# Two attentions: the second group's lead units move into a first step with its own table

### Which function is being tuned?

```python
x = x + L0_attn(layernorm(x))   # 16 heads of 8
x = x + L0_ffn(layernorm(x))    # shared expert and top 2 of 8
x = x + L1_attn(layernorm(x))   # 16 heads of 64, keys and values from a latent of 32
x = x + L1_ffn(layernorm(x))    # shared expert and top 8 of 16
# an attention, per batch and head:
scores = einsum('bhqd,bhkd->bhqk', q, k) * scale
scores = where(causal, -inf, scores)
out = einsum('bhqk,bhkd->bhqd', softmax(scores), v)
```

### Which lines change?

The first group's units alone now stand ahead of the first step. The lead units of the second group become the first of 58 (32 in the second layer) units of that step, which has a table of its own (`opening`). The second group's operands and values are loaded after the projection's sixth store rather than after its seventh and eighth. ScalarE runs one exponential of a single column before its first maxima, and waits for the stores that lent it their buffers at the slots that need them. In the second layer all 32 steps are written out, and the table of the steady steps is another one; the first layer's steady table stays.

```diff
@@ -320,5 +320,2 @@
                 store(sp, s)
-                if s == TAIL:
-                    operands.load(sp, (0, 1))
-            operands.load_v(sp, (0, 1))
@@ -346,2 +343,7 @@
                         operands.load_v(sp, (0, 0))
+                    if s == 5:
+                        sp.wait_ge(set_up, CONSTANTS + VDEPTH + 2)
+                        operands.load(sp, (0, 1))
+                        operands.load_v(sp, (0, 1))
@@ -467,4 +469,4 @@
-    def __init__(self, blocks, mark, units, values, outs):
-        self.blocks, self.mark, self.units, self.values, self.outs = blocks, mark, units, values, outs
+    def __init__(self, blocks, mark, units, values, outs, opening):
+        self.blocks, self.mark, self.units, self.values, self.outs, self.opening = blocks, mark, units, values, outs, opening
@@ -475,7 +477,10 @@
                  22, 22, 23, 23, 23, 24, 25, 25, 26, 28, 28, 28, 29, 30, 31, 31, 31, 32, 33, 33, 34),
-                (11, 17, 21, 27, 27, 30, 35, 39, 44), (15, 19))
-ORDER_1 = Order(((1, 0), (2, 0), (7, 0), (5, 0), (6, 0), (7, 1), (5, 1), (0, 0), (6, 1), (3, 0), (4, 0), (4, 1)),
-                4,
-                (0, 1, 1, 1, 2, 2, 3, 4, 5, 5, 6, 6, 8, 9, 10, 11, 11, 11, 11, 14, 14, 14, 15, 16, 16, 16),
-                (3, 10, 10, 13, 18, 18, 18, 18, 18), (7, 8))
+                (11, 17, 21, 27, 27, 30, 35, 39, 44), (15, 19),
+                (0, 0, 0, 0, 2, 2, 2, 3, 4, 5, 7, 7, 8, 8, 9, 9, 9, 11, 11, 11, 12, 13, 14, 14, 15, 15, 16, 17, 17, 17, 18,
+                 18, 19, 19, 20, 21, 22, 22, 23, 23, 24, 24, 24, 25, 26, 26, 28, 28, 29, 29, 30, 31, 31, 31, 32, 33, 33, 33))
+ORDER_1 = Order(((4, 0), (1, 0), (7, 0), (5, 0), (6, 0), (0, 0), (5, 1), (4, 1), (2, 0), (7, 1), (3, 0), (6, 1)),
+                2,
+                (0, 0, 0, 0, 2, 3, 3, 3, 5, 6, 6, 6, 8, 9, 9, 9, 10, 11, 12, 13, 13, 13, 14, 15, 15, 17),
+                (4, 8, 12, 12, 16, 16, 16, 19, 19), (7, 10),
+                (0, 0, 0, 0, 0, 0, 0, 1, 2, 2, 2, 3, 4, 6, 6, 6, 6, 7, 9, 9, 9, 10, 10, 11, 11, 13, 13, 13, 14, 15, 15, 17))
@@ -484,3 +489,3 @@
-def attention(k, name, HG, VD, scale, operands, out, work, begin, before_loads, order, PBUF, lent=()):
+def attention(k, name, HG, VD, scale, operands, out, work, begin, before_loads, order, PBUF, looped, lent={}):
     nc, sem = k.nc, k.sem
@@ -518,5 +523,4 @@
     HEAD_DONE = [max(n for (head, _, _), n in MAXIMA.items() if head == h) for h in range(HG)]
-    start_units = [(*x, 0, 0) for x in chain] + [(*x, 1, 0) for x in chain[:LEAD]]
+    start_units = [(*x, 0, 0) for x in chain]
     NLEAD, NU = LEAD, len(chain)
-    START_MAXIMA = NRED + MAXIMA[start_units[-1][1:4]]
     WIDTH = SEQ // HALVES
@@ -525,5 +529,7 @@
-    assert order.units[NU - LEAD] < NSLOT - 1
+    assert order.units[NU - LEAD] < NSLOT - 1 and order.opening[NU] < NSLOT - 1 and len(order.opening) == NU + LEAD
+    assert order.values[0] >= HG
     ahead_units = [(*x, a, slot) for (x, a), slot in zip([(x, 1) for x in chain[LEAD:]] + [(x, 2) for x in chain[:LEAD]], order.units)]
+    opening_units = [(*x, a, slot) for (x, a), slot in zip([(x, 1) for x in chain] + [(x, 2) for x in chain[:LEAD]], order.opening)]
     out_units = [("o", 0, 0, half, -1, slot) for half, slot in enumerate(order.outs)]
@@ -557,2 +563,3 @@
         held = sb("held", [P, BANKS + NP], F32)
+        table = sb("table", [P, 1], F32)
         s_ps = [c.enter_context(nc.psum_tensor(name + f"S{i}", [P, WIDTH], F32)) for i in range(BANKS)]
@@ -578,3 +585,3 @@
-            return NU + NLEAD if at(g, 0) else nth(g, NU + HALVES, NU - HALVES + (0 if at(g, NG - 1) else NLEAD))
+            return NU if at(g, 0) else nth(g, NU + HALVES, NU - HALVES + (0 if at(g, NG - 1) else NLEAD))
@@ -582,3 +589,3 @@
-            return (NU + NLEAD if at(g, 0) else g[1] * (NU + HALVES) + NU - HALVES + (0 if at(g, NG - 1) else NLEAD)) % BANKS
+            return (NU if at(g, 0) else g[1] * (NU + HALVES) + NU - HALVES + (0 if at(g, NG - 1) else NLEAD)) % BANKS
@@ -593,3 +600,3 @@
                 return in_order(out_units + [x for x in ahead_units if x[4] == 1])
-            return ahead_units if at(g, 0) else in_order(out_units + ahead_units)
+            return opening_units if at(g, 0) else in_order(out_units + ahead_units)
@@ -608,9 +615,11 @@
-            for r in range(GROUPS):
-                step((0, r))
-            with eng.Fori(1, 1 + IN_LOOP) as u:
-                for r in range(GROUPS):
-                    step((u, r))
-            for r in range(NG - GROUPS * (1 + IN_LOOP)):
-                step((1 + IN_LOOP, r))
+            written = GROUPS if looped else NG
+            for n in range(written):
+                step(divmod(n, GROUPS))
+            if looped:
+                with eng.Fori(1, 1 + IN_LOOP) as u:
+                    for r in range(GROUPS):
+                        step((u, r))
+                for r in range(NG - GROUPS * (1 + IN_LOOP)):
+                    step((1 + IN_LOOP, r))
@@ -688,3 +697,3 @@
-                                dve.wait_ge(red_done, START_MAXIMA)
+                                dve.wait_ge(red_done, NRED)
@@ -735,2 +744,3 @@
+                nc.scalar.activation(table[:, :], zero[:, 0:1], ACT.Exp)
                 for n, (kind, h, _, _, ahead, _) in enumerate(start_units):
@@ -739,4 +749,2 @@
                         set_row(act, (0, 0), h)
-                for stored in lent:
-                    act.wait_ge(*stored)
@@ -749,2 +757,6 @@
                             act.wait_ge(st_ready, nth(g, NSLOT, slot + 1))
+                            if at(g, 0) and h == 0:
+                                for stored in lent.get(p, ()):
+                                    act.wait_ge(*stored)
                             if h == 0 and not (at(g, 0) and p < PBUF):
@@ -825,3 +837,3 @@
-                        pe.wait_ge(red_done, START_MAXIMA)
+                        pe.wait_ge(red_done, NRED)
                         for b in range(SEQ // ST):
@@ -2346,4 +2358,4 @@
                                                    [work[:, 6400 + n * D:6400 + (n + 1) * D] for n in range(3)])
-                attention(k, "a0", 4, 8, 8.0 ** -0.5, rows, rows_of_0, work, rest, wait_stored(stores + v_stores), ORDER_0, PBUF_0,
-                          stores[0:2] + v_stores)
+                attention(k, "a0", 4, 8, 8.0 ** -0.5, rows, rows_of_0, work, rest, wait_stored(stores + v_stores), ORDER_0, PBUF_0, True,
+                          {0: stores[0:2], 2: v_stores})
             wf = [sb(c, f"wf{i}", [P, 8, 512], F32R) for i in range(2)]
@@ -2394,3 +2406,3 @@
                 rest, stores = project_1(k, a_q, a["L1_attn_Wkv_down"], q1, k1, v1, rows, own + spare, v_rows)
-                attention(k, "a1", 2, 32, 64.0 ** -0.5, rows, rows_of_1, work, rest, wait_stored(stores), ORDER_1, PBUF_1)
+                attention(k, "a1", 2, 32, 64.0 ** -0.5, rows, rows_of_1, work, rest, wait_stored(stores), ORDER_1, PBUF_1, False)
             xh, xl = sb(c, "xh1", [P, TOK], F32R), sb(c, "xl1", [P, TOK], F32R)
```

### What does the profiler show before the change?

How to read it: one execution, slowest core, us unless ns; L and a number is a source line. 1 busy time by engine, 2 the same in 40 slices (tenths; PEclk the granted TensorE clock), 3 DMA queues, 4 the chain that set the end, 5 groups by cost and what they waited for, 6 DMA issues and landing times. The chain is left out here.

```text
span 1989.2 us, 36615 instructions
## 1 busy us (share of the span) xinstructions
PE 1808.2 (91%) x9924; PEld 1193.4 (60%) x9926; DVE 1446.0 (73%) x6130; ACT 1189.1 (60%) x2252; POOL 617.3 (31%) x954
## 2 busy tenths in 40 slices
PE   5799999999976739985899999999999998899998
PEld 3456566566555538862455555555555568677886
DVE  6789889889647628857767777767677626877776
ACT  5177777777754739953355555556555567555554
POOL 2011111111113737760021212212121201566675
PEclk9599999999986969987799999999999998999999
DMA  6412212212050122235923232332323113356572
GB/s 193 126 23 38 40 24 37 37 26 37 5 218 17 45 70 70 67 98 198 294 55 81 55 81 63 72 73 62 80 54 80 30 66 89 88 119 140 103 134 55
DMA packets 91119, 161.12 MB, mean 81 GB/s; under 512 B 12700, under 2 KB 42538, under 8 KB 89552
## 3 DMA queue, kind: packets, MB, share of 16 engines
q1 hardware_dynamic: 85872, 150.81, 31.6%
q0 software_dynamic: 4992, 8.48, 1.3%
q10 hardware_dynamic: 96, 0.02, 0.0%
HBM read 112.68 MB, written 47.89 MB: 81 GB/s over the span
## 5 line engine op out<-in xcount | busy, mean ns | idle before, releaser
L753 ACT ACTIVATE a1work<-a1T 128x512 f32<-128x512 f32 x576 | 325.2, 598 | 266.4 <-PE a1T L856 263.0
L753 ACT ACTIVATE a0work<-a0T 128x512 f32<-128x512 f32 x576 | 318.5, 598 | 139.2 <-PE a0T L856 131.7
L701 DVE CUSTOM_DVE_ANT_0 a1ms<-a1S,mask_q 128x512 bf16<-128x512 f32 (+1 forms) x505 | 277.6, 585 | 118.8 <-issue 117.6
L701 DVE CUSTOM_DVE_ANT_0 a0ms<-a0S,mask_q 128x512 bf16<-128x512 f32 (+2 forms) x502 | 280.1, 585 | 37.7 <-issue 28.8
L836 PE MATMUL a1O<-a1work,a1v 128*33 128x512 f32 (+3 forms) x1536 | 273.5, 491 | 0.1
L856 PE MATMUL a0T<-a0q,a0k 128*128 128x512 f32 (+3 forms) x768 | 246.0, 368 | 7.7 <-ACT a0work L753 3.8
L856 PE MATMUL a1T<-a1q,a1k 97*128 97x512 f32 (+3 forms) x768 | 245.5, 375 | 5.5 <-DMA a1v<-scr_v 3.3
L797 PE MATMUL a0S<-a0k,a0q 96*128 96x512 f32 (+2 forms) x751 | 233.6, 372 | 8.3 <-DMA a0k<-scr_k 7.1
L2014 POOL TENSOR_TENSOR attn<-attn 128x512 f32<-128x512 f32 x136 | 201.6, 1497 | 106.2 <-DVE attn L1916 104.9
L797 PE MATMUL a1S<-a1k,a1q 96*128 96x512 f32 (+1 forms) x759 | 222.8, 362 | 1.4 <-PEq L1642 0.6
L856 PEld LDWEIGHTS a0T<-a0q,a0k 128*128 128x128 f32 x768 | 137.0, 190 | 118.3 <-ACT a0work L753 88.8
(11 more groups left out here) (340 smaller groups left out, 3498.7 us busy)
## 6 DMA issues: line engine op xcount, KB each, us to landing
attn<-scr_g SPq DMA_DIRECT2D x32, 1024.0 KB, 10.0
a1q<-scr_q SPq DMA_DIRECT2D x96, 256.0 KB, 4.2
a1k<-scr_k SPq DMA_DIRECT2D x96, 128.0 KB, 4.8
scr_q<-p_own SPq DMA_DIRECT2D x16, 512.0 KB, 4.2
scr_q<-attn SPq DMA_DIRECT2D x16, 512.0 KB, 5.4
a0q<-scr_q SPq DMA_DIRECT2D x48, 128.0 KB
a0k<-scr_k SPq DMA_DIRECT2D x48, 128.0 KB
scr_slots<-wp SPq DMA_DIRECT2D x1, 5980.0 KB, 18.5
```

The source lines that it names most:

```text
L701: nc.vector.tensor_tensor_reduce(masked_s[spare][:, 0:c1 - c0], buf[:, 0:c1 - c0], k.mask_q[:, SEQ - w + c0:SEQ - w + c1], 1.0, floor, ALU ...
L753: nc.scalar.activation(prob_of(g, p)[:, h, :], t_ps[slot % 2][:, :], ACT.Exp, scale=scale)\
```

### What were the times without the change?

| | before |
|---|---|
| time, median of 3 (lowest to highest) | 1988.48 us (1986.85 to 1990.03) |
| profiled execution, its own time | 1990.92 us |
| its span | 1989.2 us |
| TensorE busy | 1808.2 us (91%) |
| VectorE busy | 1446.0 us (73%) |
| ScalarE busy | 1189.1 us (60%) |
| mean granted TensorE clock | 0.947 |
| first attention, start of the first unit | 52.90 us |
| second attention, first unit to last exponential | 968.64 to 1608.0 us |

### Faster or slower?

| | before | after |
|---|---|---|
| time, median of 7 (lowest to highest) | 1990.03 us (1984.91 to 1992.14) | 1981.72 us (1979.41 to 1982.87) |
| profiled execution, its own time | 1990.92 us | 1982.34 us |
| its span | 1989.2 us | 1980.6 us |
| TensorE busy | 1808.2 us (91%) | 1802.3 us (91%) |
| VectorE busy | 1446.0 us (73%) | 1442.4 us (73%) |

What follows compares the result with a forecast made beforehand. TensorE was taken to wait at both attentions' starts and to be the bound in the second's steady steps; savings of 3, 3, 5 and 1 us sum to 12 us, giving 1976 us, range 1963 to 1988 us.

Steps and rivals of the forecast that it cites:

- Second attention's steps: Second attention's steady steps: new table spreads value products, 0.15 us a step, 5 us saved; loop written out, 1 us.
- Second attention's start: Start of the second attention: loading the second group's values before the last two stores removes a 3.26 us wait; 3 us saved.
- First attention's start: Start of the first attention: earlier second-group loads clear the queue, last row lands sooner, table load leaves the path; 3 us saved.
- The strongest way to the other side: Second attention's new steady table pairs short matmuls, waits worse by 0.5 us a step, 15 us, ending at 1997 us; slower 0.09.

### Why was the prediction right about the time, and where it was not?

**The time and the main cause.** The prediction was 1976 us, 12 us saved, in a range from 1963 to 1988 us; measured were 1981.72 against 1990.03 us, 8.3 us saved. The main cause is that the second attention became 11.3 us shorter (645.23 to 633.97 us from its first unit to its last reciprocal; 2.0 us at its start, 6.1 us in its steps, 3.1 us at its end), and that the new table and the loop written out gain together what neither gains alone: the new steady table alone left the kernel at 1.0004 of its time, the loop written out alone at 1.0006, the new table and the new starts with the loop kept at 0.9996, and all of them together at 0.9955. What the new start of the second attention is worth was not measured by a run that leaves it out. That the time fell into the range is in part luck: 3.1 us at the second attention's end, which no term held, stand for the 3 us that the first attention did not give.

**Second attention's steps: right in size, wrong in how the parts add up.** The prediction gave the new table 0.15 us a step, 5 us in all, and the loop written out 1 us on its own. The steps fell from 19.42 to 19.22 us, 6.1 us over 30 steps. (The prediction read 19.58 us as an ordinary step; that is the first step of the loop.) But the loop was priced as if it were apart from the table. With the old table its crossings, the jumps from one pass to the next, cost 0.1 to 0.2 us each, because VectorE's pause there fell under five value products in a row. The new table spreads these products and so lays the pause bare: with the loop kept, the three crossings took 20.6 to 22.8 us (21.2 to 24.4 us in the run with the table alone) against 19.2 us, and most of the gain went there. The terms were one term.

**What the shorter step consists of: partly open.** The prediction argued from ScalarE's idle time behind the clustered products and from weight loads that wait for exponentials. These waits hardly changed (68.3 to 61.7 us). What vanished is another wait, that of the last maxima's transpose for VectorE, 10.0 us in 30 steps. TensorE's starts show more of it: from the start of the matmul ahead of this transpose to the start of the one behind it, it took 0.72 us a step in the kernel before and 0.09 us in the kernel after. The matmul ahead is longer in the kernel before (512 columns, 0.24 us from its start to the next where nothing waits), which leaves about 0.45 us a step for the wait, an estimate. That is more than the 0.20 us gained, so other places of the new step take longer; the weight loads of its value products wait 10.3 us for ScalarE and 7.5 us for GpSimd, where the kernel before has 1.7 us for GpSimd alone. With the transpose one slot earlier in the new table the kernel took 2068.64 us, so its place matters; one slot later in the old table the stretch fell to 0.38 us, but the next units waited 12.6 us for ScalarE instead and the kernel gained nothing. So removing this wait was not enough by itself, and its share in the gain is argued, not shown.

**Second attention's start: right in direction.** Predicted were 3 us. The wait of 3.26 us for the second group's values went; from the first unit to the first exponential of step 1 the time fell from 39.0 to 36.9 us, 2.0 us. The granted clock, at 0.50 for most of this stretch, came to 1.00 some 23 rather than 27 us after the first unit. With the table held the same the start is worth 4.6 us; the new table takes 2.6 us of it back in the first step.

**The second attention's end: not in the sum.** From the first exponential of the last step to the last reciprocal 3.1 us went. The old table left five products for the end (28 matmuls, 4.5 us, after the last transposed scores), the new one leaves two there (8 matmuls, 1.9 us).

**First attention's start: the step that failed.** The prediction said that with the second group loaded earlier the queue would clear sooner and the last row land sooner, 3 us saved. Instead the attention ended 4.7 us later in the trace of the kernel after, and with the old first start put back the kernel was no slower (1979.47 against 1981.72 us): the term was worth nothing that the runs can tell. The row was not held by the second group's loads: from 76 to 78 us, before the row was sent, the DMA share had come down to 0.04. What the row follows in every trace is the third group's loads, which are sent as soon as the projection's last stores have landed: at 77.2 us before and 77.8 us after, and TensorE goes on 13.0 and 13.9 us later, at 90.24 and 91.67 us. In the other runs these loads were sent between 73.5 and 79.1 us, and TensorE went on 12.2 to 14.5 us after each (in two of them it was the third head's row that it waited for). No run moved these loads; that they hold the row is read from the traces and not tested. The change leaves them where they are. It also lets the new loads end the projection's block, so that the first unit started at 56.22 rather than 52.90 us, and it takes the lead units out of the wait for the row, which hid them. With the second group's loads alone put back among the last two stores the first unit came back to 53.24 us but the kernel stayed at 1980.90 us. With the lead units put back too it took 1979.47 us, an interval that overlaps the changed kernel's; and the same start ended up to 5 us apart in different executions.

Much of that spread goes with the granted clock, which was at 0.50 in most of this start. Where it came to 1.00 for good at 92.0 and 92.3 us, the last reciprocal stood at 564.2 and 564.5 us; at 94.7 us (the kernel before) it stood at 566.6 us, at 96.5 and 97.7 us at 569.0 and 568.9 us, and at 100.7 us (the kernel after) and 100.9 us at 571.3 and 571.8 us. In two more executions of the changed first attention the clock rose at 94.3 and 94.4 us, and the last reciprocal stood at 567.6 and 569.3 us. So the same first attention ended up to 3.8 us apart, and how much of the 4.7 us belongs to the change is open.

The Trainium skill, "DMA: Bandwidth & Descriptors", section "Queues, rings and completion order", says that a transfer's semaphore increment lands only after every earlier write of the same DMA engine, across its queues. The traces fit this: the row, 4 KB, was sent on ScalarE's queue at 84.77 us while SyncE's loads of 77.8 us were in flight, and released TensorE 6.9 us later, once they had ended (the DMA share was 0.42 from 88 to 90 us and 0.00 from 90 to 92 us). That the order of the writes held the row, and not bandwidth that it shared with the loads, no run here shows.

**The strongest way to the other side**, a new table that packs worse by 0.5 us a step, did not happen: the new step is 0.20 us shorter. A loss did lie in this place, but at the loop's crossings, and the change removed it by writing the loop out.

### What carries over to other kernels?

A schedule that removes idle time also removes the cover under which something else was free: before a table is judged, look at what ran unseen in the gap that it closes, here VectorE's pause at the loop's jump. Try such a pair of changes together and each alone, since neither may show anything by itself. The small transfer on the critical path here came a nearly fixed time after large loads that were in flight when it was sent, though another queue sent it; so look first at what is in flight at that moment, and not at what was loaded earlier.

### What was not expected of the hardware?

VectorE's pause at this loop's jump is microseconds: 3.06 to 3.76 us at the six crossings of the two runs with the new table and the loop, with units ready for it, and none of this kind with the loop written out. The Trainium skill, "Advanced Engine Details and Errata", section "Control Flow Timing", gives about 108 ns for a compare-and-branch; the trace has some thirty times that between two instructions of VectorE. The same page's section "ISA Cache" says that the cache holds two lines of 256 instructions each; that a refill is what VectorE waits for, no run here shows.

A short wait of TensorE can cost more than itself. After waits of 0.94 and 0.18 us at one of these crossings the granted clock fell from 1.00 to 0.50 in the stretch from 1226 to 1228 us, and the step was 3.4 us longer than its neighbours. The clock fell in three of the six crossing steps, which took 22.62, 22.77 and 24.37 us; it stayed at 1.00 in the other three, which took 20.59, 20.87 and 21.19 us. The single wait does not tell them apart: at the crossing of 21.19 us TensorE had waited 1.06 us, longer than the 0.94 us at the one of 22.62 us. With the transpose one slot earlier in the new table, TensorE waited 1.9 us for it in a step, the granted clock was 0.96 to 0.97 in stretches of 100 us, and the step took 22.2 rather than 19.2 us on average. In the first attention's first step the clock came to 1.00 for good at about 101 us in the kernel after and at about 95 us in the kernel before, 9.0 and 4.5 us after TensorE had gone on from the wait for the row.
